# One-core transformer block: an earlier full query projection, reordered VectorE work, and interleaved slot rows

## What was changed

It does four things. (1) `all_queries(0)` is issued right behind `first_queries`, through bank 5 instead of bank 6, on TensorE, ScalarE and VectorE; the small product for `gsum` moves from bank 5 to bank 6, and one group of four filler matmuls becomes two. (2) VectorE's list at the start has `maxima(0, 0)` ahead of `k_lo(2)` and two maxima of quad 1 around `k_lo(3)`, ahead of the statistics of the second half; TensorE computes three rough blocks of quad 1 before it turns the maxima of quad 0. (3) In the expert loop `low_out(e - 1)` stands ahead of `pick_turned(e + 1)`. (4) The slot numbers are repeated in the other order, so that expert e has the partitions e, e+8, e+16 and so on, and the broadcast DMA reads those.

```diff
+        slrep, = lay(arena_c, ([P, T, P // E0, E0],))
...
+        QUERY_BANKS = (5, 6)
...
-                own = slotT[e * P // E0:(e + 1) * P // E0, None, :]
+                own = slotT[e:P:E0, None, :]
...
             def all_q_lo(b):
-                dve.scalar_tensor_tensor(qlo[:, b, :], bank[:, 6, :], const("bq")[:, 1:2], f32(qhi[:, b, :]),
+                dve.scalar_tensor_tensor(qlo[:, b, :], bank[:, QUERY_BANKS[b], :], const("bq")[:, 1:2], f32(qhi[:, b, :]),
...
             first_q_lo()
+            all_q_lo(0)
+            maxima(0, 0)
             k_lo(2)
-            maxima(0, 0)
-            all_q_lo(0)
             maxima(0, 1)
+            maxima(1, 0)
             k_lo(3)
+            maxima(1, 1)
             dve.wait_ge(L["x1"], 16)
             second = measure(x, TB)
-            maxima(1, 0)
-            maxima(1, 1)
             maxima(1, 2)
             maxima(1, 3)
             center(second, x, xn, TB, "xn_ready")
...
+                if e:
+                    low_out(e - 1)
                 if e + 1 < E0:
                     pick_turned(e + 1)
                 if e:
-                    low_out(e - 1)
                     for t in range(*SECOND_PICKS.get(e, (0, 0))):
                         picks(1, t)
...
             first_queries()          # ScalarE
+            all_queries(0)
             keys(2)
...
-            all_queries(0)
             keys(3)
...
-                act.copy(screp[:, ts], slot[:, ts, :, None].broadcast_to([P, TB, E0, P // E0])).then_inc(Z["sreps_ready"], 1)
+                act.copy(slrep[:, ts], slot[:, ts, None, :].broadcast_to([P, TB, P // E0, E0])).then_inc(Z["sreps_ready"], 1)
...
             def all_queries(b):      # TensorE
-                take6(Z["alllo_ready"], b + 1)
+                if b:
+                    take6(Z["alllo_ready"], b + 1)
                 pe.wait_ge(Z["xnT_ready"], b + 1)
-                pe.matmul(bank[:, 6, :], wq, xnT[:, b * S:(b + 1) * S], start=True, stop=True).then_inc(Z["q_psum"], 1)
+                pe.matmul(bank[:, QUERY_BANKS[b], :], wq, xnT[:, b * S:(b + 1) * S], start=True, stop=True).then_inc(Z["q_psum"], 1)
...
             first_queries()
+            all_queries(0)
             keys(2)
             pe.wait_ge(L["gate"], 16)
-            pe.matmul(bank[:, 5, 0:E0], neghalf[:, 0:1].broadcast_to([P, P]), gate[:, :], start=True, stop=True)\
+            take6(Z["gsum_ready"], 1)
+            pe.matmul(bank[:, 6, 0:E0], neghalf[:, 0:1].broadcast_to([P, P]), gate[:, :], start=True, stop=True)\
                 .then_inc(Z["gsum_psum"], 1)
-            early_work(4, 0)
+            early_work(2, 0)
             rough(0, 0)
-            all_queries(0)
             keys(3)
             rough(0, 1)
             pe.wait_ge(Z["max_done"], 1)
             early_work(4, 0)
+            rough(1, 0)
+            rough(1, 1)
+            rough(1, 2)
             maxima(0)
             values(0, 0)
             scores(0, 0)
-            rough(1, 0)
-            rough(1, 1)
             scores(0, 1)
-            rough(1, 2)
             rough(1, 3)
```

More of the change, by code:

```diff
@@ L1076, in all_queries @@
                 act.wait_ge(Z["q_psum"], b + 2)
-                act.activation(qhi[:, b, :], bank[:, 6, :], ACT.Identity, bias=const("bq")[:, 1:2])\
+                act.activation(qhi[:, b, :], bank[:, QUERY_BANKS[b], :], ACT.Identity, bias=const("bq")[:, 1:2])\
                     .then_inc(Z["allhi_ready"], 1)
@@ L1133, in _ @@
             first_queries()
+            all_queries(0)
             keys(2)
             act.wait_ge(Z["gsum_psum"], 1)
-            act.mul(gsum[:, :], bank[:, 5, 0:E0], 2.0 / D).then_inc(Z["gsum_ready"], 1)
+            act.mul(gsum[:, :], bank[:, 6, 0:E0], 2.0 / D).then_inc(Z["gsum_ready"], 1)
             def exponents(c, i):
@@ L1509, in rough @@
                         pe.wait_ge(Z["klo_ready"], 2)
-                        pe.wait_ge(Z["gsum_ready"], 1)
+                        pe.wait_ge(Z["alllo_ready"], 1)
                     for t, parts in ((0, ((0, 512), (512, HALF))), (1, ((HALF, 1024), (1024, 2 * HALF)))):
@@ L1515, in rough @@
                 else:
-                    before = maxes(cc, part - 3) if part > 2 else maxes(cc - 1, part + 3) if cc > 1 else maxes(0, 1)
+                    before = maxes(cc, part - 3) if part > 2 else maxes(cc - 1, part + 3) if cc > 1 else maxes(0, 0)
                     pe.wait_ge(Z["max_done"], before)
@@ L1840, in slots_turned @@
                 for i in range(TB):
-                    ins = turn(bank[:, 3 + b, i * P:(i + 1) * P], screp[:, b * TB + i].rearrange("p e j -> p (e j)"))
+                    ins = turn(bank[:, 3 + b, i * P:(i + 1) * P], slrep[:, b * TB + i].rearrange("p j e -> p (j e)"))
                 ins.then_inc(Z["slotT_psum"], 1)
```

## The computation

```python
x = x + xattn16(layernorm(x), ctx)          # 16 heads of 8; softmax(q k / sqrt(8)) v, 154 keys
x = x + expert_choice_ffn(layernorm(x))     # 8 experts, each takes its 128 best tokens (top_k over tokens),
                                            # normalise, fc1 128->512, gelu, fc2 512->128, * weight, scatter-add
x = x + masked_xattn(layernorm(x), ctx)     # one head, mask over the 154 keys
x = x + moe_ffn(layernorm(x))               # 32 experts, top 8 of sigmoid affinities, plus a shared expert
```

## Baseline

| | before |
|---|---|
| median of three runs | 236.71 us |
| profiled execution, its own time | 236.68 us |
| its span | 234.8 us |
| granted TensorE clock, mean | 0.999 of full speed |
| TensorE matmul busy | 217.9 us (93%) |
| VectorE busy | 166.4 us (71%) |
| ScalarE busy | 129.3 us (55%) |
| GpSimd busy | 89.0 us (38%) |
| chain that ended last, TensorE | 72% |
| chain that ended last, VectorE | 15% |
| chain that ended last, DMA | 4% |

### One profiled run, no edit

One profiled execution on the slowest core, in us unless ns is written; L12 is line 12 of the kernel. 1 busy time (PEld: TensorE's weight loads), 2 busy tenths in 40 slices (PEclk: granted clock), 3 DMA queues, 4 the chain that ended last, 5 costly groups with the idle time before them and its releaser, 6 DMA issues.

```text
span 234.8 us, 3698 instructions
## 1 busy us (share of the span) xinstructions
PE 217.9 (93%) x1210; PEld 154.0 (66%) x1210; DVE 166.4 (71%) x424; ACT 129.3 (55%) x268; POOL 89.0 (38%) x134
## 2 busy tenths in 40 slices
PE   8979998999998878979999998988999999999994
PEld 2446545664555245668688966755888888888884
DVE  2689876671378877656241788888988889888875
ACT  2426557679622546842544676885464555545461
POOL 6235998020749700000492303242453355345000
PEclk9999999999999999999999999999999999999999
DMA  6416668300000000688143000000112311300002
GB/s 222 139 45 179 274 135 336 123 0 0 1 3 0 0 1 3 87 119 131 25 135 92 0 0 4 0 0 0 45 48 49 85 46 46 78 15 0 0 3 89
DMA packets 7448, 15.01 MB, mean 64 GB/s; under 512 B 1283, under 2 KB 2659, under 8 KB 7174
## 3 DMA queue, kind: packets, MB, share of 16 engines
q1 hardware_dynamic: 6598, 14.01, 22.7%
q10 hardware_dynamic: 832, 0.78, 1.1%
HBM read 10.78 MB, written 0.52 MB: 48 GB/s over the span
## 4 chain that ended last, share of the span: by engine, by line
PE 72%; DVE 15%; ACT 5%; DMA 4%; issue 3%; POOL 1%; DVEq 0%; ACTq 0%; POOLq 0%
PE bank L2048 6%; PE bank L2052 6%; PE bank L2049 6%; PE bank L1420 5%; PE bank L1560 5%; PE bank L1546 5%; PE bank L1501 4%; DMA arena_c<-arena_c 4%; PE bank L1446 3%; PE bank L2085 3%; PE bank L1904 3%; DVE att L761 3%; PE bank L2063 3%; PE bank L2082 3%; PE bank L2083 3%
## 5 line engine op out<-in xcount | busy, mean ns | idle before, releaser
L1347 ACT ACTIVATE arena_d<-bank,bias 128x512 f32<-128x512 f32 x33 | 22.7, 687 | 29.9 <-PE bank L2052 29.9
L951 DVE SCALAR_TENSOR_TENSOR arena_d<-bank,bias,arena_d 128x512 f32<-128x512 f32 x33 | 24.7, 750 | 9.7 <-ACT arena_d L1347 9.4
L614 DVE TENSOR_REDUCE smax<-bank 128x3 f32<-128x462 f32 (+2 forms) x44 | 25.2, 618 | 8.4 <-PE bank L1501 8.4
L1144 ACT ACTIVATE arena_c<-bank 128x512 f32<-128x512 f32 x40 | 22.6, 598 | 10.2 <-PE bank L1560 5.4
L2048 PE MATMUL bank<-arena_b 128*128 128x512 f32 x68 | 27.0, 397 | 0.4 <-DVE arena_d L962 0.4
L2052 PE MATMUL bank<-arena_b 128*128 128x512 f32 x68 | 26.6, 392 | 0.0
L2049 PE MATMUL bank<-arena_b 128*128 128x512 f32 x68 | 26.5, 390 | 0.0
L509 POOL CAST arena_b<-rec 128x512 fp32r<-128x512 f32 x17 | 14.1, 831 | 28.3 <-PE bank L2085 28.2
L962 DVE TENSOR_TENSOR arena_d<-arena_d,bank 128x512 f32<-128x512 f32 x31 | 21.1, 681 | 0.6 <-PE bank L2063 0.3
L391 POOL TENSOR_TENSOR rstd<-vareps,neghalf 128x4 f32<-128x4 f32 x8 | 8.1, 1011 | 33.0 <-DVE vareps L556 24.8
L1363 ACT CAST arena_a<-arena_d 128x512 fp32r<-128x512 f32 x32 | 19.6, 612 | 1.1 <-DVE arena_d L962 1.1
(11 more groups left out here) (265 smaller groups left out, 494.0 us busy)
## 6 DMA issues: line engine op xcount, KB each, us to landing
rec<-in_rec SPq DMA_DIRECT2D x17, 257.0 KB, 2.6
arena_d<-in_fc SPq DMA_DIRECT2D x1, 2048.0 KB, 9.1
fc<-in_fc SPq DMA_DIRECT2D x1, 2048.0 KB, 7.9
arena_c<-arena_c SPq DMA_DIRECT2D x8, 256.0 KB, 4.4
arena_a<-yhi SPq DMA_DIRECT2D x14, 64.0 KB, 2.0
x<-in_x SPq DMA_DIRECT2D x2, 256.0 KB, 4.2
arena_a<-ylo SPq DMA_DIRECT2D x7, 64.0 KB, 2.0
pack<-in_pack ACTq DMA_DIRECT2D x1, 382.0 KB, 5.5
```

The costliest lines, as they stand in the source:

```text
L614: dve.tensor_reduce(dst, src, AX.X, ALU.max).then_inc(Z["max_done"], 1)
L951: dve.scalar_tensor_tensor(to[:, k % 2, :], bank[:, 2 + k % 2, :], bias[:, u % SPLITS, 1:2], sil[:, k % 2, :], ALU.add, ALU.mult).then_inc ...
L1144: act.activation(pT[:, n % RING, :], bank[:, 3 + n % 2, :], ACT.Exp, scale=float(DH) ** -0.5)\
L1347: act.activation(sil[:, k % 2, :], bank[:, k % 2, :], f, bias=bias[:, STEPS[k][0] % SPLITS, 0:1])\
```

## Timing with the edit

New time over old: 1.0066, so slower.

The changed kernel takes 238.09 us (median of six runs, 236.85 to 239.84) against 236.55 us before (six runs, 236.43 to 237.25): a ratio of 1.0066, 95% interval 1.0039 to 1.0092. It is slower by about 1.6 us, and its runs lie 3.0 us apart where those before lay 0.8 apart.

The account below looks back on a forecast made before the run. TensorE was taken to carry most of the chain, waiting for VectorE's order where the change acts. 236.7 - 1.2 (expert loop) + 0.9 (attention start) = 236.4, lowered to 236.2 us for absorbed loss; range 235.0 to 237.5 us.

Parts of the forecast that it names:

- this order and this wait: Attention start: third key group's low part behind a 1.44 us maximum delays fourth key product and second rough block; 0.9 us loss.
- The first rough block slipped as forecast: Attention start: the full projection stands ahead of the first rough block, which slips by about 0.5 us from 11.58 us.
- the give-back: Attention start: two early maxima of quad 1 need no wait afterwards and return about 0.5 us of later idle time.
- absorbed: Attention start: laying out of the queries starts earlier, absorbing some of the loss; forecast goes from 236.4 to 236.2 us.
- The early projection: Attention start: full projection of the queries ahead of the first rough block, which slips by about 0.5 us.
- The expert loop: First scatter: low output made first removes TensorE's 1.19 us idle time; 1.2 us taken off.
- its two parts would not add up: Expert loop: low output first and faster broadcasts from interleaved source rows cover the same 1.19 us.
- The way to the slower side: Loop gains half its idle time, quad 0's late turned maxima hold exponents back 1.6 us: 237.7 us; slower chance 0.20.

## Afterwards

### Why the prediction was wrong

The forecast was 236.2 us, between 235.0 and 237.5 us, with a chance of 0.20 for slower. The kernel took 238.09 us, 0.66% more than before (ratio 1.0039 to 1.0092).

**The main cause.** In VectorE's list the low part of the third key group (`k_lo(2)`, 0.54 us) was put behind the first row maximum (`maxima(0, 0)`, 1.44 us). TensorE's product for the fourth key group (`keys(3)`) waits for that low part, the second block of rough scores (`rough(0, 1)`) stands behind the product, and the second maximum waits for the block. TensorE sat idle for 2.10 us (13.27 to 15.37 us), and after that its granted clock fell from full (2.4 GHz) to half (1.2 GHz) from 16.5 to 20 us. With that one line put back ahead of the maximum, and all the rest of the change in place, the kernel took 234.92 us, 0.75% less than before the change.

**The start: the mechanism was foreseen, its size was not.** The prediction named this order and this wait, and put the loss at 0.9 us. Measured, it is 2.8 us: the whole change has a ratio of 1.0066, and the kernel before with only the change in the loop over the experts has 0.9948. Two terms failed.

1. *The clock was left out.* The prediction has no term for what idle time of TensorE does to its clock. With seven filler matmuls in the idle stretch, which change no order of real work, the granted clock stayed at full and the kernel took 237.03 us, a ratio of 1.0016: the half clock costs 0.5%, about 1.2 us, by the ratios, and 0.83 us by the two profiled runs. The spread of the changed kernel's runs goes with it: 236.85 us at a mean clock of 1.000, some 238.0 at 0.993, 238.97 at 0.986 and 239.84 at 0.978, about 1.0 us for each 0.007. The Trainium skill, in "TensorE: Matmul & The Clock Gate" under "What's actually happening", says that in three measured kernels the gate's setting was only ever half or full. The stretches here agree: they read 1.00 and 0.50, with 0.54 and 0.55 only in the two in which it changed.
2. *The order alone was put at 0.9 us and is 1.6 us* (1.0016 / 0.9948; in the trace with fillers the delay is 1.60 us at the start of the expert loop, 92.89 against 91.29 us). The first rough block slipped as forecast (by 0.49 us in the run with fillers, forecast 0.5), and the second maximum started 1.80 us late (16.57 against 14.77 us, forecast 1.7). The step that failed is the give-back. The prediction had 0.5 us returned because two maxima of the next quad of heads were already out of the way, which leaves 1.2 of the 1.7 us; yet it put the centring of the second half of the tokens (`center(second, ...)`) only 1.0 us late, charged 0.9, and took off 0.2 more as absorbed. In the run with fillers the centring still started 1.64 us late (22.52 against 20.88 us), so 0.16 us was returned. The idle time that was to come back, ahead of those maxima, had been 0.48 us; with only two of them left behind the statistics, VectorE was done before GpSimd had the reciprocal root (`rstd`) and waited 0.20 us for it, and the maxima, split up, took 0.1 us more of VectorE's time. Behind that nothing was absorbed: TensorE's stream carried the delay whole, 2.70 us at 24.83 us and 2.69 us at 93.98 us in the changed kernel.

**The early projection was charged 0.5 us, and no run shows that cost in the time.** The prediction charged it on the first rough block. That slip is real, but in the kernel with the key part put back the second rough block starts at 13.37 us against 13.47 us before, and the expert loop starts at 90.92 us against 91.29. That kernel also beats the one with the loop's part alone, 0.9925 against 0.9948, about 0.5 us less, though the two intervals overlap (0.9908 to 0.9941 and 0.9934 to 0.9963). So the projection, the moved maxima and the new place of the rough blocks together cost nothing, and probably gain; which of them gains was not tried.

**The expert loop: the mechanism was right, the term a little small.** The prediction took off 1.2 us, for the 1.19 us in which TensorE waited for the first expert's low output. The loop's two changes alone gave a ratio of 0.9948 (0.9934 to 0.9963), 1.2 us less. That its two parts would not add up held too: with the low outputs moved alone the ratio was 0.9942, with the interleaved slot rows alone 0.9934, with both 0.9948, all inside each other's intervals. Inside the traces the gain is larger and steadier: the loop took 37.27 us before and 35.79 to 35.92 us in all six kernels measured with one part or both. The reason is in the start of the first scatter: with the low outputs moved alone it came 1.43 us earlier, 102.62 against 104.05 us, as the wait of 1.19 us is counted from the modelled end of the matmul before, and without the wait the scatter starts ahead of that end (102.62 against 102.87 us). The broadcasts did get faster, 3.0 us from issue to landing instead of 4.4. The Trainium skill, in "SBUF — State Buffer" under "Door 1: The DMA port swizzle", says that a DMA's rate depends on how many SBUF ports its partitions reach, and that partitions 0 to 15 reach four of sixteen, measured there at 104 GB/s for 1 MiB. An estimate by its formula is that sixteen rows eight apart reach eight. The trace agrees in direction: most slices of the broadcasts before show 97 to 114 GB/s, and after the change 139 to 223 GB/s.

**The way to the slower side** had the exponents held back by 1.6 us by the late turned maxima of the first quad, and half of the loop's gain lost, for 237.7 us. The loop lost none of its gain. The turned maxima were late by more than that, 2.36 us with the fillers (19.18 against 16.82 us) and 3.41 us in the changed kernel (20.23 us), though part of it was made up before the second half's tokens were turned. The clock, which that sentence did not have, did the rest.

### What to carry to other kernels

Before a small producer is put behind a long one on the same engine, follow its consumer on the other engine one step further: here 0.54 us of work behind 1.44 us moved a product, a rough block and the next maximum, and cost 1.6 us by order alone. When a reorder opens or lengthens an idle stretch of TensorE, price it twice, once as a wait and once as a possible half clock behind it, and look at the granted clock by stretch and at the spread of the runs; in this kernel a few fillers in the stretch told the two apart and got the second back. Two changes that remove the same wait should be counted once: either of them was worth the whole gain of the loop, 1.2 to 1.5 us. And a stage is measured best inside the traces, from its first row to its last: the loop's gain agreed there within 0.13 us over six kernels, while the medians also carry how late each execution reached the loop.

### What the runs showed of the hardware that was not expected

Idle time of 1.46 us ahead of the turned maxima (15.37 to 16.82 us) left the clock at 1.00 in the kernel before; 2.10 us in the same part of the changed kernel was followed by 3.5 us at half clock, and the fall came more than a microsecond after the engine was busy again. With fillers in that stretch an idle time of 1.15 us, from 18.0 to 19.2 us, left the clock at 1.00. In one run of six of the changed kernel the mean clock was 1.000 with the same instructions, so whether it falls is not settled by the order alone. Why two runs had 0.986 and 0.978 was not seen, as neither has a trace.

A DMA inside SBUF that reads sixteen partitions and writes 128 took 4.4 us for 256 KB with neighbouring source rows and 3.0 us with rows eight apart, with the same bytes and the same number of issues.
